# The router's product streamed with 8 columns instead of 96

### What is the reference?

```python
x = x + gnn(layernorm(x), adj, W1, b1, W2, b2, fusion_w)   # 5 groups of nodes, two graph convolutions each

def ffn(x, Wr, br, ln_g, ln_b, W1, b1, W2, b2):            # x = layernorm(x) is passed in
    B, S, D = x.shape                                      # E, H = 8, 512
    xt = x.reshape(B * S, D)
    logits = xt @ Wr + br                                  # D x E = 128 x 8
    probs = softmax(logits, axis=-1)
    top_p, top_idx = top_k(probs, 2)
    weights = top_p / top_p.sum(axis=-1, keepdims=True)
    xn = layernorm(xt)
    xe = xn[None] * ln_g[:, None, :] + ln_b[:, None, :]
    h = gelu(einsum('end,edh->enh', xe, W1) + b1[:, None, :])
    y = einsum('enh,ehd->end', h, W2) + b2[:, None, :]
    sel = take_along_axis(transpose(y, (1, 0, 2)), top_idx[:, :, None], axis=1)
    return (weights[:, :, None] * sel).sum(axis=1).reshape(B, S, D)
x = x + ffn(layernorm(x), ...)
```

### What does the change do?

`LOGW`, the width of the router's tile and of each routing product, becomes `E` = 8. The tile `wr` shrinks to 128 x 8, its zeroing to the same, and each of the 128 routing products moves 8 columns and writes 8 columns of bank 7.

```diff
@@ -66,7 +66,7 @@
 SECOND_AT = 10
 FIRST_AT = 16
 EARLY = NQ - FIRST_AT
-LOGW = 96
+LOGW = E
 NBIAS, RSTD, WA, WB, TOKEN = 128, 129, 130, 131, 132
```

### Where does the old version spend its time?

One profiled execution on the slowest core, in us unless ns is written; L12 is line 12 of the kernel. 1 busy time (PEld: TensorE's weight loads), 2 busy tenths in 40 slices (PEclk: granted clock), 3 DMA queues, 4 the chain that ended last, 5 costly groups with the idle time before them and its releaser, 6 DMA issues.

```text
span 815.5 us, 27716 instructions
## 1 busy us (share of the span) xinstructions
PE 662.0 (81%) x9224; PEld 612.0 (75%) x9224; DVE 548.3 (67%) x1592; ACT 512.9 (63%) x1038; POOL 397.7 (49%) x524
## 2 busy tenths in 40 slices
PE   0178786867677941079999999999999999999996
PEld 0167666766553240069999999999999999999996
DVE  5815756637763365057788787878878787887875
ACT  2456535635211130068888888888888888888884
POOL 4000037677675714235555555556555554655654
PEclk9999987969966565579999999999999999999999
DMA  9882444573525712977777987789778979899960
GB/s 242 260 236 69 134 109 114 88 136 87 110 81 103 238 40 60 232 280 237 240 243 233 331 306 236 236 297 335 235 236 292 342 241 386 250 388 359 385 218 24
DMA packets 116503, 176.69 MB, mean 217 GB/s; under 512 B 27948, under 2 KB 83005, under 8 KB 115568
## 3 DMA queue, kind: packets, MB, share of 16 engines
q1 hardware_dynamic: 98448, 154.65, 59.5%
q0 software_dynamic: 16000, 20.61, 9.7%
q10 hardware_dynamic: 2016, 0.95, 1.0%
HBM read 206.52 MB, written 32.75 MB: 293 GB/s over the span
## 4 chain that ended last, share of the span: by engine, by line
PE 64%; DVE 14%; DMA 11%; SPq 4%; ACT 3%; issue 2%; ACTq 1%; POOL 0%; POOLq 0%; DVEq 0%
PE bank L948 9%; PE bank L950 9%; PE bank L949 9%; PE bank L965 8%; PE bank L964 8%; PE bank L963 8%; DMA npack<-nt 7%; PE bank L935 2%; PE bank L959 2%; PE bank L882 2%; PE bank L883 2%; DMA pay_rows<-padding 2%; DVE stat L1062 2%; DVE gpost L1230 1%; PE bank L801 1%
## 5 line engine op out<-in xcount | busy, mean ns | idle before, releaser
L593 POOL DMA_INDIRECT out<-pay x156 | 163.8, 1050 | 193.8 <-DVE pay L1350 139.8
L1355 DVE SCALAR_TENSOR_TENSOR pay<-pay 128x512 f16<-128x512 f32 x312 | 218.2, 700 | 52.6 <-ACT pay L755 52.5
L750 ACT ACTIVATE pay<-bank 128x512 f32<-128x512 f32 x312 | 186.4, 597 | 61.6 <-PE bank L950 60.6
L551 POOL DMA_INDIRECT pay_rows<-pay,slot x128 | 127.0, 993 | 173.0 <-DVE slot L1182 135.2
L755 ACT ACTIVATE pay<-pay 128x512 f16<-128x512 f32 x312 | 193.9, 622 | 0.0
L948 PE MATMUL bank<-pay,stage 128*128 128x128 f16 x624 | 113.6, 220 | 1.0 <-DVE pay L1355 0.9
L950 PE MATMUL bank<-pay,stage 128*128 128x128 f16 x624 | 113.5, 220 | 0.0
L949 PE MATMUL bank<-pay,stage 128*128 128x128 f16 x624 | 113.5, 220 | 0.0
L964 PE MATMUL bank<-pay 128*128 128x128 f16 x624 | 112.6, 219 | 0.0
L950 PE MATMUL bank<-pay 128*128 128x128 f16 x624 | 112.6, 219 | 0.0
L965 PE MATMUL bank<-pay 128*128 128x128 f16 x624 | 112.6, 219 | 0.0
(11 more groups left out here) (202 smaller groups left out, 1702.4 us busy)
## 6 DMA issues: line engine op xcount, KB each, us to landing
stage<-w_blocks SPq DMA_DIRECT2D x156, 544.0 KB
pay<-w_blocks SPq DMA_DIRECT2D x156, 544.0 KB
pay<-pay_rows SPq DMA_DIRECT2D x158, 66.5 KB, 3.9
pay<-in_x SPq DMA_DIRECT2D x3, 2048.0 KB, 12.5
w_blocks<-split_w SPq DMA_DIRECT2D x8, 512.0 KB
out<-pay POOLq DMA_INDIRECT x156, 3.9
stage<-in_L_ffn_W SPq DMA_DIRECT2D x1, 2048.0 KB
stage<-in_L_ffn_W SPq DMA_DIRECT2D x4, 512.0 KB
```

Source lines behind the costliest of these rows:

```text
L551: nc.gpsimd.indirect_dma_start(out=pay_dram, out_offset=bass.IndirectOffsetOnAxis(ap=slot[:, n:n + 1], axis=0), in_=pay[:, n, :], in_offse ...
L593: nc.gpsimd.indirect_dma_start(out=out_rows, out_offset=bass.IndirectOffsetOnAxis(ap=prow[s][:, TOKEN:TOKEN + 1].bitcast(I32), axis=0), in ...
L750: nc.scalar.activation(hid[v % 4], bank[2 + v % 4][:, :], ACT.Gelu, scale=1.0 / S4096).then_inc(gelu_ready, 1)
L1355: V.scalar_tensor_tensor(out=hl[v % 4], in0=hid[v % 4], scalar=S64, in1=hh[v % 4], op0=ALU.mult, op1=ALU.subtract).then_inc(split_ready, 1)
```

### What were the times without the change?

| | |
|---|---|
| time, median of 3 runs (lowest to highest) | 820.89 us (818.2 to 821.03) |
| profiled execution, its own time | 817.24 us |
| its span, from first to last instruction | 815.5 us |
| granted TensorE clock, mean over the span | 0.904 |
| PE / PEld busy share of the span | 81% / 75% |
| DVE / ACT / POOL busy share of the span | 67% / 63% / 49% |
| routing product, L801: matmul records, busy | 256, 39.2 us |
| transposes for it, L790: records, busy | 128, 19.4 us |
| idle of PE before L801, ended by | 9.3 us ACT yT L656, 7.3 us DVE logit L1112 |

### What was expected?

The first 350 us was taken as bound by a chain of waits led by packed adjacency row transfers; 820.9 - 0.8 = 820.1 us, plus about 1.9 for the last chunk's clock, gave 822 us, range 817 to 833.

### Faster or slower?

Change in run time: +0.7%.

The changed kernel takes 826.3 us (median of 14 runs, 822.6 to 832.77) against 821.13 us for the kernel before in the same comparison (14 runs, 817.74 to 824.8). The ratio is 1.007, with a 95% interval of 1.0049 to 1.0091: slower by 0.7%. The instruction counts are the same, 27,716 in all and 9,224 matmul records.

A forecast was written before the change was run, and what follows sets the result against it.

The forecast's parts named there:

- the one danger: TensorE's clock in the first 350 us: narrower products may raise it later, since being busy does not by itself raise it.
- the loads pace the routing product: Line 801: two loads of 128x128 float32 weights per product stay, sixteen taking 3.49 us at half clock; almost nothing won.
- the tail of a block: Part of a routing block behind its last load: 0.16 us at full clock, 0.24 at half; removal saves under 1 us.
- the three to five blocks counted: Line 801's 11.3 us on the chain of waits, taken as three to five routing blocks of 2.02 to 3.73 us.
- the last chunk would lose its rise of the clock: Last chunk's second routing block stays at half clock: costs 1.7 us; about 1.9 us was added to the forecast.
- the term for the stages before it: Several stages ahead of the last chunk each lose a block's worth of clock: 3 to 10 us on top.
- a case that it held at a third to two fifths: Narrower products raise the clock later, several earlier stages losing a block's worth each, 3 to 10 us; a third to two fifths.
- the row that would have told this: Profile row cited in the prediction: clock 0.50 through 10 us of TensorE constantly busy with 512-column float32 products.
- The expert tiles: Work behind the first 350 us of the kernel, put at 435 us and said to be untouched.

### Why was the prediction partly right?

The prediction was that almost nothing would be won, since the loads and not the 96 columns pace the product, and that the one danger was a clock that rises later; it put the time at 822 us, with 817 to 833 us as the range, and 0.38 on slower. The time is 826.3 us against 821.13, inside the range, but on the side that was given less than an even chance: a loss of 1.1 us was the forecast, and 5.2 us were measured.

- The kernel became slower because TensorE spent more of the first 350 us at 1.2 GHz, half its full clock. The mean granted clock of an execution fell from 0.892 to 0.909 before to 0.873 to 0.886 after, and with it also products grew that the change doesn't touch: the 400-column ones of the graph layer from 14.5 to 20.8 us in the profiled executions. The first place is at 50 to 53 us: in all five kernels whose early products are 8 columns wide the clock falls from 1.00 to 0.50 in, or just ahead of, the second routing block of sixteen records, and the 400-column product behind it takes 3.0 us; in the three with 96 or 48 columns the clock stays and it takes 1.5 to 1.6 us. With 48 columns instead of 8 both time and clock lay in between (ratio 1.0034 and 0.888, against 1.007 and 0.8805 with 8 columns), so the loss follows the width. In the profiled executions 2.75 of the 9.0 us between the two lie behind the last routing product, around a transfer that took 17.9 us instead of 13.9; whether that belongs to the change is not shown.
- That the loads pace the routing product was right. Sixteen of them took 3.49 us at half clock and 1.86 us at full, with 96 columns and with 8.
- That the tail of a block would vanish was too much: 0.16 us at full clock and 0.24 us at half were forecast, and 0.07 us (2.02 to 1.95) and 0.15 us (3.73 to 3.58) were measured. Over the three to five blocks counted, that makes about 0.4 us instead of 0.8 (an estimate from these figures), too small to matter either way.
- That the last chunk would lose its rise of the clock was right, and so was the size: 1.7 to 1.9 us were forecast. With only this chunk's products made narrow, it took 15.34 us from the first transposes to the one-hot, as in the changed kernel, against 13.84 us before: 1.5 us.
- The step that failed is the term for the stages before it. The prediction reckoned 1.9 us of clock in all, that is, the last chunk alone, and left 3 to 10 us more to a case that it held at a third to two fifths. The measured 826.3 - 821.1 = 5.2 us, less the 1.5 us of the last chunk, leaves 3.7 us for the 112 products ahead of it and whatever else differs. With those alone made narrow the kernel was slower by a ratio of 1.0023 (interval 1.0002 to 1.0044), 1.9 us of 820.12; the interval reaches to 3.6 us. So the term is about 2 us by the one and 3.7 by the other, and it should have been in the likeliest case. The reason given was short too: the prediction spoke only of a clock that rises later, and the traces also show one that falls, from 1.00 to 0.50 at 50 to 53 us, between and under 8-column products.
- The forecast had the row that would have told this. TensorE was busy for the whole of 10 us with float32 products of 512 columns, and its clock stayed at 0.50. That a unit is busy does not bring the clock up, so replacing busy columns by busy loads need not be neutral. The early stages hold 112 of the 128 products and cross between the two levels again and again, with a chance to lose a rise, or to fall, at each. The same row also bounds what was learned: those products stream columns without a break, and the clock did not rise, so a mere count of columns is not the rule.
- The expert tiles, put at 435 us and left out of the sum, take 464 us; they were indeed untouched (464.2 us before, 464.6 after).

The Trainium skill, in "TensorE: Matmul & The Clock Gate", Part 1, says that the clock follows how busy the engine has been recently. By busy time as the profile counts it, this case's traces don't bear that out: the narrow routing blocks, back to back with transposes, kept TensorE busy from 298.4 to 309.0 us in the changed kernel with the clock at 0.50 throughout. The measurement decides, and what counted here was not the busy share of the row.

That other streamed work can stand in for the wide product was seen once, with eleven bf16 products of 128 columns added ahead of each four narrow ones in the last chunk: the clock went from 0.50 to 1.00 in its second pair of fours, and the narrow products of the last four took 1.01 us instead of 1.8. The kernel took 826.12 us in its single run, so no time is shown to be won. Three such products ahead of each four, everywhere, were too few: the last chunk stayed at 0.50, and the kernel took 825.82 us. A burst of 70 of them ahead of the last chunk raised the clock before it began, where the 512-column float32 products ahead of the burst had not, and the clock fell back to 0.50 within the first narrow block; the kernel took 823.93 us.

What stays open is how loads and streamed columns, in float32 and in bf16, count for the clock: 96 float32 columns against a 128x128 load hold it and 8 don't, while 512-column float32 products didn't raise it. Open is also how much the burst's fall owed to the wait of 2.77 us ahead of the block. That a fuller replacement of the columns over the whole first part brings the time back was not tried.

### What carries over to other kernels?

In a part of a kernel where TensorE goes in and out of its full clock, don't value a product by its own records: ask what it does for the clock of the products behind it. Where loads pace a float32 product, narrowing it from 96 to 8 columns against a load of 128 saved next to nothing here (0.07 us per sixteen records at full clock) and took the clock from the products around it. Before leaving such columns out, compare the granted clock over many executions, as one profile's arrival times differ by some us for the same work.

### What did the runs show of the hardware that was not expected?

The clock can stay low under unbroken work, and it can fall within a block that leaves no idle time. It stayed at 0.50 through 10 us of 512-column float32 products in the kernel before and through 10.6 us of transposes and 8-column products in the changed one. In all five kernels whose early products are 8 columns wide it fell from 1.00 to 0.50 between 50 and 53 us, in or just ahead of the second routing block, and in the three with 96 or 48 columns it stayed at 1.00. In the kernel with the burst it fell again at about 307 us within a block of 8-column products, 2 us behind a wait of 2.77 us. A product of 8 columns against a 128x128 float32 load costs the same as one of 96 to within 4%: 1.95 against 2.02 us for sixteen records at full clock, 3.58 against 3.73 us at half.
